# Differential attention: values in a Walsh basis whose first column carries the softmax denominators, with the work around it put in another order

**Profiler page.** How to read it: one execution, slowest core, us unless ns; L and a number is a source line. 1 busy time by engine, 2 the same in 40 slices (tenths; PEclk the granted TensorE clock), 3 DMA queues, 4 the chain that set the end, 5 groups by cost and what they waited for, 6 DMA issues and landing times. The chain is left out here.

```text
span 699.3 us, 15646 instructions
## 1 busy us (share of the span) xinstructions
PE 552.8 (79%) x5109; PEld 355.4 (51%) x5111; DVE 464.8 (66%) x970; ACT 455.0 (65%) x984; POOL 152.7 (22%) x159
## 2 busy tenths in 40 slices
PE   4405768999999999999999994639703868897996
PEld 2304334555566555656655542618602546665674
DVE  0697547876777877777787733675696677846354
ACT  1767755887877898887889773617632435664563
POOL 0403014353222333322233040311105002100000
PEclk9857979999999999999999996568955986889898
DMA  8000725344355443435544200000014211000000
GB/s 132 0 0 9 189 75 136 96 113 115 94 136 136 112 114 103 124 92 136 136 112 114 49 3 8 21 0 1 0 31 96 63 30 39 20 9 11 13 11 15
DMA packets 62934, 47.19 MB, mean 67 GB/s; under 512 B 28391, under 2 KB 56498, under 8 KB 62770
## 3 DMA queue, kind: packets, MB, share of 16 engines
q1 hardware_dynamic: 61642, 46.20, 27.0%
q10 hardware_dynamic: 1256, 0.53, 0.4%
HBM read 30.59 MB, written 15.72 MB: 66 GB/s over the span
## 5 line engine op out<-in xcount | busy, mean ns | idle before, releaser
L930 DVE TENSOR_REDUCE NM<-PS 128x2 f32<-128x510 f32 x256 | 169.3, 685 | 83.5 <-PE PS L707 81.8
L845 ACT ACTIVATE EX<-PS 128x512 f32<-128x512 f32 x256 | 148.2, 593 | 56.6 <-PE PS L716 54.4
L716 PE MATMUL PS<-QS,KS 99*128 99x256 bf16 x512 | 100.1, 279 | 6.8 <-DMA QS<-MT 5.8
L707 PE MATMUL PS<-KS,QS 96*128 96x255 bf16 x512 | 99.2, 276 | 4.1 <-DVE NM L930 2.8
L716 PEld LDWEIGHTS PS<-QS,KS 99*128 99x128 bf16 x512 | 38.4, 98 | 66.2 <-issue 40.5
L731 PE MATMUL PS<-EX,ones 128*32 128x256 f32 (+1 forms) x1024 | 69.5, 389 | 0.0
L731 PE MATMUL PS<-EX,V 128*32 128x256 f32 (+1 forms) x1024 | 68.7, 385 | 0.0
L707 PEld LDWEIGHTS PS<-KS,QS 96*128 96x128 bf16 x512 | 48.3, 99 | 16.8 <-DVE NM L930 8.3
L557 POOL TENSOR_TENSOR QR<-QR,QP 128x512 f32<-128x512 f32 x28 | 32.5, 1162 | 100.1 <-ACT QR L805 99.8
L1029 POOL TENSOR_TENSOR O<-AH 128x256 f32<-128x256 f32 x32 | 23.4, 731 | 141.6 <-DVE AH L951 141.6
L2089 DVE TENSOR_TENSOR WM<-PS,G 128x640 f32<-128x640 f32 x16 | 13.2, 823 | 39.5 <-PE PS L1782 39.5
(11 more groups left out here) (300 smaller groups left out, 1106.0 us busy)
## 6 DMA issues: line engine op xcount, KB each, us to landing
parts_scratch<-QP SPq DMA_DIRECT2D x32, 384.0 KB, 3.0
QS<-parts_scratch SPq DMA_DIRECT2D x32, 192.0 KB, 3.3
KS<-parts_scratch SPq DMA_DIRECT2D x32, 192.0 KB, 3.4
QS<-parts_scratch SPq DMA_DIRECT2D x32, 128.0 KB, 3.1
KS<-parts_scratch SPq DMA_DIRECT2D x32, 128.0 KB, 3.3
QS<-parts_scratch SPq DMA_DIRECT2D x32, 64.0 KB, 3.1
KS<-parts_scratch SPq DMA_DIRECT2D x32, 64.0 KB, 3.1
WF<-k SPq DMA_DIRECT2D x2, 657.0 KB, 6.9
```

The lines of the kernel that those rows point to most:

```text
L707: mm = nc.tensor.matmul(PS[:, s % 2, NTP * j:NTP * j + NT], QS[t.p][0:STACK, s, TP * j:TP * j + TP], KS[t.p][0:STACK, s, 0:NT], start=True ...
L716: mm = nc.tensor.matmul(PS[:, 2 + s % 2, NTP * j:NTP * j + NTP], KS[t.p][:, ORDER[s], TP * j:TP * j + TP], QS[t.p][:, ORDER[s], :], start= ...
L845: nc.scalar.activation(EX[s // 4 % 2][:, s % 4].rearrange("p j t -> p (j t)"), PS[:, 2 + s % 2, :], ACT.Exp).then_inc(exps_ready, 1)
L930: nc.vector.tensor_reduce(NM[:, s, :], PS[:, s % 2, :].rearrange("p (j k) -> p j k", j=2)[:, :, 0:NT], AX.X, ALU.max, negate=True).then_in ...
```

**Timings so far.**

| what | before |
|---|---|
| time, median of 3 | 697.88 us (697.62 to 699.87) |
| the profiled execution: its time, its span | 701.08 us, 699.3 us |
| PE busy over the span | 552.8 us (79%) |
| DVE, ACT, POOL busy over the span | 464.8, 455.0, 152.7 us |
| stretch 125 to 430 us (attention): PE, DVE, ACT, POOL busy of 305 us | 296.14, 218.13, 245.90, 92.68 us |
| granted TensorE clock in that stretch | 0.99 |
| stretch 150 to 420 us: L731, matmuls with values and with ones | 864 and 856 instructions |
| same stretch, VectorE's four small operations for one half of the row maxima (L938 to L941) | 219, 420, 175, 183 ns |
| same stretch, GpSimd's `join` (L1029), one | 731 ns |

**Computes.**

```python
x = layernorm(h)
q = x @ Wq; k, v = split(x @ Wkv)          # q, k: 16 maps of width 16; v: 8 heads of width 32
attn = softmax(einsum('bhid,bhjd->bhij', q * DH ** -0.5, k), axis=-1)
attn = attn.reshape(b, H, 2, n, n)
attn = attn[:, :, 0] - lam * attn[:, :, 1]
out = einsum('bhij,bhjd->bhid', attn, v)
mu = mean(out, -1); var = var(out, -1)
out = (out - mu) * rsqrt(var + LN_EPS) * ln_gamma + ln_beta
out = out * (1.0 - LAMBDA_INIT)
h = h + (out * sigmoid(x @ Wg + bg)) @ Wout + bout
```

**Patch.** The value weights are turned by a Walsh matrix (sums and differences, five rounds) before they are split. The first of a head's 32 columns is then the head's mean over the width, which the normalisation removes, and the program writes ones there instead: the product of exponentials and values has the denominators in its first row, and the matmuls with ones are gone. VectorE spreads that row over the 32 partitions of a head (`stream_shuffle`), ScalarE inverts it for two quads at once, VectorE scales two quads at once, GpSimd weights and adds. Another pair of fp32 matmuls turns the heads back (`expand_heads`). GpSimd takes over the second half of the split of the row maxima, queries and keys are projected three batches ahead, and the slots are dealt anew; the residual is added one batch later.

```diff
-    average = np.kron(np.eye(128 // VH), np.full((VH, VH), 1.0 / VH)).astype(np.float32)
+    walsh = np.ones((1, 1))
+    while len(walsh) < VH:
+        walsh = np.block([[walsh, walsh], [walsh, -walsh]])
+    walsh[:, 0] = 0
+    average = np.kron(np.eye(128 // VH), np.full((VH, VH), 1.0 / VH ** 2) * (np.arange(VH) > 0)[:, None]).astype(np.float32)
+    expand = np.kron(np.eye(128 // VH), walsh.T / VH).astype(np.float32)
...
+                    if s == 1:
+                        vec.wait_ge(weights_in, 64)
+                        for r in range(5):
+                            step = VH >> (r + 1)
+                            src, dst = ((WV[:], WF[:, 512:768]), (WF[:, 512:768], WV[:]))[r % 2]
+                            src = src.rearrange("p (a s b) -> p s a b", s=2, b=step)
+                            dst = dst.rearrange("p (a s b) -> p s a b", s=2, b=step)
+                            after(vec, values_turned, 2 * r)
+                            nc.vector.tensor_tensor(dst[:, 0], src[:, 0], src[:, 1], ALU.add).then_inc(values_turned, 1)
+                            nc.vector.tensor_tensor(dst[:, 1], src[:, 0], src[:, 1], ALU.subtract).then_inc(values_turned, 1)
                 for s, (n, u) in enumerate(((0, 0), (0, 1), (1, 0), (1, 1))):
...
-            SLOT = {"turn second half": 1, "queries": 2, "keys": 1, "values": 6, "variances": 10, "turn first half": 10,
-                    "output": 15, "inverse 2": 0, "queries copied": 3, "keys copied": 2, "inverse 3": 3, "second half copied": 1,
-                    "values copied": 6, "squares": 8, "inverse 0": 7, "rstd": 10, "first half copied": 11,
-                    "inverse 1": 12, "scale 2": 2, "queries second": 5, "keys second": 4, "scale 3": 6,
-                    "split first half": 8, "scale 0": 9, "head norm": 11, "scale 1": 14, "residual": 15}
+            SLOT = {"turn second half": 2, "keys": 1, "queries": 6, "values": 14, "variances": 10, "expansion": 12, "turn first half": 11,
+                    "output": 15, "second half copied": 3, "keys copied": 2, "queries copied": 7, "keys second": 6, "queries second": 10,
+                    "values copied": 15, "inverse 1": 4, "squares": 9, "rstd": 11, "inverse 0": 13, "first half copied": 12,
+                    "spread 1": 2, "scale 1": 5, "spread 0": 10, "head norm": 13, "scale 0": 15, "residual": 0}
...
-                step(Signal(0, 0), True, True, False)
-                step(Signal(0, 1), True, True, True)
-                with eng.Fori(0, B // 2 - 2) as i:
-                    step(Signal(i, 2), True, True, True)
-                    step(Signal(i, 3), True, True, True)
-                step(Signal(0, B - 2), False, True, True)
-                step(Signal(0, B - 1), False, False, True)
+                step(Signal(0, 0), True, True, True, False)
+                step(Signal(0, 1), True, True, True, True)
+                with eng.Fori(0, B // 2 - 3) as i:
+                    step(Signal(i, 2), True, True, True, True)
+                    step(Signal(i, 3), True, True, True, True)
+                step(Signal(0, B - 4), True, True, True, True)
+                step(Signal(0, B - 3), False, True, True, True)
+                step(Signal(0, B - 2), False, False, True, True)
...
+            def split_max(eng, ops, chain, t, g, passed):
+
+                after(eng, max_turned, t.n * 2 + (g - 1))
+                wait_apart(eng, maxes_taken, t.n * 16 + HALF * (g + 1), passed)
+                nm = NM[:, HALF * g:HALF * g + HALF].rearrange("p h j -> p j h")
+                part = NP[:, g]
+                chain.at = t.n * 3
+                chain.link(ops.tensor_copy(part[:, :, 0, :], nm))
+                chain.step(ops.tensor_tensor(NR[g][:], nm, part[:, :, 0, :], ALU.subtract))
+                wait_apart(eng, chain.sem, chain.at, passed)
+                chain.link(ops.tensor_copy(part[:, :, 1, :], NR[g][:]))
+                ops.tensor_tensor(part[:, :, 2, :], NR[g][:], part[:, :, 1, :], ALU.subtract).then_inc(max_parts[g], 1)
...
+                def expand_heads(t):
+
+                    pe.wait_ge(act_chain2, t.n + 1)
+                    for g in range(2):
+                        mm = nc.tensor.matmul(PS[:, 6, NTP * g:NTP * g + NTP], expand[:], O[:, g, :], start=True, stop=True)
+                    mm.then_inc(expanded, 1)
...
-                def values(t, q, piece):
-
-                    half, j = divmod(piece, 2)
-                    if piece == 0:
-                        pe.wait_ge(exps_ready, t.n * 16 + (4 * q + 4))
-                        if q == 0:
-                            pe.wait_ge(v_copied, t.n + 1)
-                        after(pe, quad_scaled, t.n * 4 + (q - 1))
-                    rows = TP if j == 0 else LAST
-                    for c in range(4):
-                        head = 4 * (q // 2) + c
-                        w = V[t.p][0:rows, j, VH * head:VH * head + VH] if half == 0 else ones[0:rows, :]
-                        mm = nc.tensor.matmul(PS[32 * c:32 * c + 32, 4 + q % 2, NTP * half:NTP * half + NTP], w, EX[q % 2][0:rows, c, j, :], start=(j == 0), stop=(j == 1))
-                    if piece == 3:
-                        mm.then_inc(quad_done, 1)
+                def values(t, q):
+
+                    pe.wait_ge(exps_ready, t.n * 16 + (4 * q + 4))
+                    if q == 0:
+                        pe.wait_ge(v_copied, t.n + 1)
+                    if q % 2 == 0:
+                        after(pe, pair_scaled, t.n * 2 + (q // 2 - 1))
+                    for j, rows in enumerate((TP, LAST)):
+                        for c in range(4):
+                            head = 4 * (q // 2) + c
+                            mm = nc.tensor.matmul(PS[32 * c:32 * c + 32, 4 + q // 2, NTP * (q % 2):NTP * (q % 2) + NTP],
+                                                  V[t.p][0:rows, j, VH * head:VH * head + VH], EX[q % 2][0:rows, c, j, :], start=(j == 0), stop=(j == 1))
...
-                        if s % 2:
-                            for piece in (s % 4 - 1, s % 4):
-                                if s >= 4:
-                                    values(b, s // 4 - 1, piece)
-                                elif tail:
-                                    values(b.next(-1), 3, piece)
+                        if s % 4 == 1:
+                            if s >= 4:
+                                values(b, s // 4 - 1)
+                            elif tail:
+                                values(b.next(-1), 3)
+                        if s == SLOT["expansion"] and tail:
+                            expand_heads(b.next(-1))
...
-                def inverse(t, q):
-                    act.wait_ge(quad_done, t.n * 4 + (q + 1))
-                    after(act, quad_scaled, t.n * 4 + (q - 1))
-                    chain2.at = t.n * 4 + q
-                    chain2.link(nc.scalar.activation(IN[q % 2][:], PS[:, 4 + q % 2, NTP:2 * NTP], ACT.Ln))
-                    nc.scalar.activation(IN[q % 2][:], IN[q % 2][:], ACT.Exp, scale=-1.0).then_inc(inv_ready, 1)
+                def inverse(t, g):
+                    act.wait_ge(sums_spread, t.n * 2 + (g + 1))
+                    chain2.at = t.n * 2 + g
+                    chain2.link(nc.scalar.activation(IN[g][:], IN[g][:], ACT.Ln))
...
+                    q_take(Signal(0, 2))
+                    k_take(Signal(0, 2))
+                    second(Signal(0, 2), 0, q_left, q_second)
+                    second(Signal(0, 2), 1, k_left, k_second)
...
                 def head_norm(t):
-                    vec.wait_ge(heads_out, t.n * 2 + 2)
+                    vec.wait_ge(expanded, t.n + 1)
                     vec.wait_ge(hrstd_ready, t.n + 1)
-                    nc.vector.scalar_tensor_tensor(out=Y[:], in0=O[:], scalar=GB[:, 2:3], in1=RS[:], op0=ALU.mult, op1=ALU.mult).then_inc(head_normed, 1)
+                    nc.vector.scalar_tensor_tensor(out=Y[:], in0=PS[:, 6, :].rearrange("p (g t) -> p g t", g=2), scalar=GB[:, 2:3], in1=RS[:], op0=ALU.mult, op1=ALU.mult).then_inc(head_normed, 1)
...
-                def split_max(t, g):
-                    vec.wait_ge(maxes_taken, t.n * 16 + HALF * (g + 1))
-                    after(vec, max_turned, t.n * 2 + (g - 1))
-                    nm = NM[:, HALF * g:HALF * g + HALF].rearrange("p h j -> p j h")
-                    part = NP[:, g]
-                    chain.at = t.n * 6 + 3 * g
-                    chain.link(nc.vector.tensor_copy(part[:, :, 0, :], nm))
-                    chain.link(nc.vector.tensor_tensor(NR[:], nm, part[:, :, 0, :], ALU.subtract))
-                    chain.link(nc.vector.tensor_copy(part[:, :, 1, :], NR[:]))
-                    nc.vector.tensor_tensor(part[:, :, 2, :], NR[:], part[:, :, 1, :], ALU.subtract).then_inc(max_parts, 1)
-
-                def scale_quad(t, q):
-                    vec.wait_ge(inv_ready, t.n * 4 + (q + 1))
-
-                    after(vec, heads_out, t.n * 2 + (q // 2 - 1))
```

(146 more changed lines are left out.)

102 lines of the change are left out of this document (47 added, 55 removed).

**Estimate beforehand.** TensorE was taken to bound the attention at 20.0 us a batch; 2.1 us less gives 31 us over 15 steady batches, with 5 us more for prologue and tail: 697.9 - 31 + 5 = 672 us, range 656 to 688 us.

**Outcome.** Run time went up by 0.52%.

The kernel after the change takes 703.35 us (median of 20 runs, 697.71 to 706.77) against 699.19 us of the kernel before on the same chips (median of 20): ratio 1.0052, 95% interval 1.0035 to 1.0069. It is slower by half a per cent, where a gain of 26 us was forecast. The profiled execution has a span of 699.6 us, against 699.3 us before.

The account below looks back on a forecast made before the run.

Parts of the forecast that it names:

- GpSimd grows from 6 to about 9 us, which is still free.: GpSimd in a steady attention batch: its work grows from 6 to about 9 us, at no cost in time.
- about 1 us: VectorE in a batch: the work it loses when one split of the row maxima is taken from it, about 1 us.
- TensorE sets the pace: Attention loop: a batch takes 20.0 us and TensorE is busy for 19.96 of them at the full granted clock.
- all of this lies on the path: TensorE per batch: 4.0 us of ones matmuls go, a 1.03 us expansion comes; its work falls to about 16.9 us.
- I estimate one more microsecond of such waits: Attention batch: slots no longer all hide behind TensorE and expansion awaits the logarithm; 1 us of waits, giving 17.9 us.
- A longer prologue and tail: Both ends of the kernel: third batch's projections, copies and Walsh rounds, then expansion and two joins; 5 us more.
- The strongest way to a slower time: Attention batch: dependent chains come late, TensorE waits 3.7 us, a batch takes 20.6 us, kernel 712 us; chance of slower 0.06.

**Why the prediction was wrong.**

**The main cause: VectorE's small operations ran into GpSimd's long ones.** The forecast was 672 us, 26 us less than before; the kernel took 703.4 us, and the collision is 24 of the 31 us between them. The change has VectorE split the first half of the row maxima just when GpSimd, with its sums put first, does the queries' difference and the third parts. Two operations of VectorE, 0.17 us each when free, took 1.16 and 1.08 us, each until GpSimd's running instruction ended. TensorE then stood for 2.0 us in every batch, and behind most of these stands its granted clock fell (0.66 over 4 us in the batch shown). From the last map before the stand to the map behind the expansion that batch took 7.07 us (296.31 to 303.38); with the overlap gone the same stretch took 4.57 us (279.37 to 283.94). That is 2.5 of the 2.6 us between 21.9 us a batch and the 19.3 us that remain without the overlap. With one wait added, so that GpSimd begins after VectorE's split, the kernel took 679.7 us in place of 703.4; with that split moved to GpSimd altogether it took 679.4 us. Both took away the long operations, the stand and the fall of the clock.

No run parts the stand from the clock, but the trace does roughly: the one batch among the nine whose clock stayed at 1.00 behind its stand took 20.9 us, the other eight 22.1 us on average. So the fall of the clock cost about 1.2 us in a batch that had it, and the stand about 1.6 us over the 19.3 us.

The Trainium skill states the rule on its page "SBUF — State Buffer", section "Who interferes with whom": a VectorE instruction with two SBUF inputs, or a cast in a mode that uses both port pairs, shares a port pair with a GpSimd instruction that reads SBUF, and whichever starts second is blocked for the whole of the other's instruction. The trace agrees in time: the cast started 0.03 us after GpSimd's 1.16 us operation and ended with it. In which mode the cast ran, and that the ports are what held it, no run here shows. The row maxima themselves, a reduction out of PSUM, were not held: 681 ns after, 685 ns before.

**"GpSimd grows from 6 to about 9 us, which is still free."** This is the step that failed: GpSimd's added work was put at no cost because the engine had room. The size was right (8.72 us in a stretch of 20 us), the conclusion was not: an engine with more than half of its time idle can still hold another one up, and its busy share doesn't show that. The profile before had the sign of it: of VectorE's four small operations of the split, one had a mean of 420 ns where its twin on the same shape had 175 to 183 ns, among the numbers that were added up to "about 1 us". The timeline of the kernel before shows such an operation held until GpSimd's sum ended (295.33 and 295.30 us):

```profile
294.56 0.74 POOL L1029 TENSOR_TENSOR O<-AH 128x256 f32<-128x256 f32 x1
...
294.68 0.65 DVE L939 TENSOR_TENSOR NR<-NM,NP 128x16 f32<-128x16 f32 x1
```

TensorE stood nowhere behind it in that kernel (busy for 19.96 of the 20 us from 280 to 300 us), so it showed in no wait.

**TensorE sets the pace, and "all of this lies on the path".** TensorE was busy for 19.96 of 20 us, and the four blocks of matmuls with ones, 1.0 us each, were counted as 4.0 us off the path. With these matmuls left out of the old kernel and nothing else moved, a batch fell by 0.3 us (20.5 to 20.2) and the kernel took 694.5 us: TensorE's time came back as waits, 2.4 us a batch for ScalarE's exponentials and 0.8 us for the transfer of the row maxima. ScalarE ran without a gap for half of that batch and stood idle in places of the other half. As the trace reads, the engines are the limit in different parts of a batch; that two PSUM banks carry little work from one part to the next is an argument that no run tested. So the removal alone was worth 5 us, and it is the new order of the slots, taken with the rest of the change, that makes more of it: without the collision the whole change gives 1.2 us a batch (20.5 to 19.3) and 20 us in all.

**"I estimate one more microsecond of such waits."** This is the second term that was too small, for the waits of TensorE once the engines no longer hide behind it. From 20.5 us a batch, 4.0 less and 1.0 more for the expansion are 17.5 us; without the collision the batch took 19.3 us, 1.8 us more. TensorE's idle time there was 17.0 of 215 us, 1.5 us a batch. The forecast of 17.9 us also started from 20.0 us, the width of the window that was read, where the batch was 20.4 to 20.5; and its own rows give 17.0 us of work (19.96 - 4.0 + 1.03), not 16.9. These waits aren't ScalarE's total work: a logarithm pass of 0.6 us left out of slot 4 gave 0.1 us a batch, left out of slot 13 nothing. Which of the waits left (0.74 us for an exponential behind the copies of the keys, 0.29 us for the logarithm before the expansion, and smaller ones) holds the batch stays open.

**A longer prologue and tail, an estimated 5 us.** Wrong in sign over the start, and too large in sum. TensorE's first matmuls for the variances of the heads come at 124.85 us where they came at 131.76, 7 us earlier, though the prologue has a third batch in it; the stacking of the first batch is no longer queued behind that of the second (first copy of row maxima issued at 88.09 us, before at 92.88 us). This is read, not tried. The last batches of the loop went from 76.6 us to 70.8 us (eleventh to fifteenth variances). The queries and keys of the signals run out there: one operation of VectorE was still held at 360.73 us (1.18 us) and one at 378.50 us (0.88 us, beside GpSimd's work for the next stage), but the stands behind them were 0.9 and 0.8 us and the clock was 1.00. Without these two gains the 12.5 us that the nine full batches lost (9 x 21.9 against 9 x 20.5) would have shown in full; with them, and 0.6 us more from the fifteenth variances to the end (285.12 us before, 285.75 us after), the spans come out at 699.3 and 699.6 us.

**The strongest way to a slower time** was near the truth in its form: chains that come too late, TensorE standing at them. It named 3.7 us of waits a batch and got a chance of 6 in 100. The measured stand was at one place and had one removable cause, not the length of the chains: with four more operations in GpSimd's chain, but none of VectorE's beside GpSimd's long ones, the kernel took 679.4 us.

**What to carry to other kernels.**

Before work is moved between VectorE and GpSimd, or put at the same time on both, look at small VectorE operations with two SBUF inputs, or casts within SBUF: a chain of them can lose one whole GpSimd instruction at each link (here 1.16 and 1.08 us where they take 0.17 us), and an uneven mean among operations of one shape is the sign (420 ns beside 175 and 183 ns in the kernel before). If the trace shows it, put one wait where the long operation gives way to the short ones; here a wait added to the least busy engine was worth 24 us. And a busy share of 99.8% doesn't say that work taken off that engine shortens the loop: ask in which part of the loop each engine's queue runs without a gap.

**What was not expected of the hardware.**

- A stand of TensorE of 2.0 us a batch, in a loop that otherwise keeps it busy, was followed eight times of ten by a lower granted clock (0.72 to 0.78 over some 6 us, 0.66 over 4 us in the batch shown) and twice by 1.00. In the kernels without that stand the clock was 1.00 from 125 to 340 us, though TensorE was idle for 1.5 us a batch with the one wait added (longest wait 0.7 us) and for 3.2 us a batch in the old order without the matmuls with ones (34.2 of 215 us, longest wait 1.2 us).
- GpSimd's multiplication by a per-partition scalar on 128x256 fp32 took 925 ns, its addition of two tensors of that shape 727 ns.
- On 128x16, GpSimd's casts and subtractions took 198 and 218 to 223 ns, hardly more than VectorE's 174 ns; at such sizes the two engines are close.
